# Fourth layer's attention: two PSUM banks for the max pass and three for the scores, in place of three and two

## The diff under test

The fourth layer's rings become banks 3 and 4 for maxes and 5, 6 and 7 for scores. As 64 score slots of a batch are no multiple of three, the score's bank is counted through all batches by a new helper. The third layer has 40 slots a batch and two score banks, so its banks stay as they were.

```diff
--- before.py
+++ after.py
@@ -604,12 +604,15 @@
             emptied(L, f"mr{g}", act.copy(L.nmT[:, g % 2, :], view))
 
 
+        def score_bank(L, b, n):
+            return L.ST[(b.index * NG * L.slots + n) % len(L.ST)]
+
         def pe_scores(pe, L, b, g, i):
             Qx, Kx = copy_of(L.Qx, b), copy_of(L.Kx, b)
             if i == 0:
                 pe.wait_ge(L.nmrow.sem, L.nmrow.at(b, 16 * (g + 1)))
             n = g * L.slots + i
-            st = L.ST[n % len(L.ST)]
+            st = score_bank(L, b, n)
             pe.wait_ge(L.st_free.sem, L.st_free.at(b, n + 1 - len(L.ST)))
             for j, kb, c in L.blocks[i]:
                 h = g * HG + j
@@ -2262,10 +2265,10 @@
 
 
         def layer3():
-            mx_banks = [bank[3], bank[4], bank[7]]
+            mx_banks = [bank[3], bank[4]]
             L = attention_plan(3, False, ["xnT", "k", "q", "v", "merit", "h1"],
                                ["pt0", "pt1", "h0", "pt2", "pt3", "mix", "aT", "out"],
-                               mx_banks, [bank[5], bank[6]], 8, None, True, copies=NHALF)
+                               mx_banks, [bank[5], bank[6], bank[7]], 8, None, True, copies=NHALF)
             s = lambda name, k, before=0: Signal(sem(f"{name}3"), k, before)
             L.scale, L.shrink = 1.0, inverse_scale[:]
             L.shifted = carve([P, HANKEL])
```

## The program it belongs to

```python
q = split_heads(x @ Wq + bq); k = split_heads(x @ Wk + bk); v = split_heads(x @ Wv + bv)
energy = jnp.einsum('bhqd,bhkd->bhqk', q, k)
energy = energy + bias[None]              # bias_table[clip(i - j + N - 1, 0, 248)]
att = jax.nn.softmax(energy / (scaling * temp), axis=-1)
out = jnp.einsum('bhqk,bhkd->bhqd', att, v)
return out.transpose(0, 2, 1, 3).reshape(B, N, C) @ Wp + bp
```

## The kernel as it stood

| | |
|---|---|
| time, median of 3 (lowest, highest) | 2467.57 us (2463.65, 2467.97) |
| profiled execution: own time, span | 2473.23 us, 2471.4 us |
| mean granted TensorE clock | 0.961 |
| PE busy over the span | 2204.7 us (89%) |
| DVE busy | 1552.6 us (63%) |
| ACT busy | 1251.9 us (51%) |
| from 1850 to 2440 us: PE, DVE, ACT busy | 545.60, 449.79, 361.98 of 590 us |
| the same stretch: granted TensorE clock, DMA share | 0.98, 0.16 |

### Profiler output for the unedited kernel

How to read it: one execution, slowest core, us unless ns; L and a number is a source line. 1 busy time by engine, 2 the same in 40 slices (tenths; PEclk the granted TensorE clock), 3 DMA queues, 4 the chain that set the end, 5 groups by cost and what they waited for, 6 DMA issues and landing times. The chain is left out here.

```text
span 2471.4 us, 45948 instructions
## 1 busy us (share of the span) xinstructions
PE 2204.7 (89%) x15686; PEld 1368.9 (55%) x15686; DVE 1552.6 (63%) x4383; ACT 1251.9 (51%) x2385; POOL 485.1 (20%) x527
## 2 busy tenths in 40 slices
PE   5899999999994799999996899989987999999998
PEld 3555555799993467667894344444453433444343
DVE  5788888111112588887432777777776777788773
ACT  3555555555543333332233455555553666666665
POOL 3444443000004444440002111111101000111100
PEclk8999999999996799999997699999998999999999
DMA  4222222587773101110563222111131111111110
GB/s 132 93 93 88 81 85 89 162 229 223 227 227 110 32 25 30 29 30 5 165 193 87 72 65 61 59 59 59 55 90 58 35 64 62 46 63 54 50 46 15
DMA packets 142985, 213.06 MB, mean 86 GB/s; under 512 B 23416, under 2 KB 96017, under 8 KB 142753
## 3 DMA queue, kind: packets, MB, share of 16 engines
q1 hardware_dynamic: 130544, 187.68, 24.9%
q0 software_dynamic: 10240, 20.99, 2.9%
q10 hardware_dynamic: 1968, 1.44, 0.2%
HBM read 157.98 MB, written 50.89 MB: 85 GB/s over the span
## 5 line engine op out<-in xcount | busy, mean ns | idle before, releaser
L639 ACT ACTIVATE arena<-bank 128x512 f32<-128x512 f32 x1152 | 669.3, 599 | 488.9 <-PE bank L629 296.0
L565 DVE TENSOR_REDUCE arena<-bank 128x1 f32<-128x512 f32 (+4 forms) x1216 | 718.6, 615 | 284.9 <-PE bank L554 172.7
L548 PE MATMUL bank<-arena 125*128 125x512 bf16 (+3 forms) x1536 | 463.7, 340 | 27.1 <-DVE arena L565 15.8
L618 PE MATMUL bank<-arena 128*128 128x512 bf16 (+3 forms) x1536 | 444.5, 330 | 22.2 <-DMA arena<-arena 12.0
L654 PE MATMUL bank<-arena 128*32 128x512 f32 (+3 forms) x3072 | 317.4, 496 | 0.8 <-ACT arena L639 0.7
L618 PEld LDWEIGHTS bank<-arena 128*128 128x128 bf16 x1536 | 139.1, 99 | 274.7 <-ACT arena L639 169.0
L971 POOL DMA_INDIRECT back_rows<-sorted_out,back_now x160 | 157.9, 987 | 509.1 <-issue 221.7
L548 PEld LDWEIGHTS bank<-arena 125*128 125x128 bf16 x1536 | 144.0, 100 | 182.0 <-DVE arena L565 99.3
L1254 ACT ACTIVATE arena<-bank,arena 128x256 f32<-128x256 f32 x316 | 130.2, 470 | 145.1 <-PE bank L1304 145.1
L1399 DVE TENSOR_TENSOR arena<-bank,arena 128x256 f32<-128x256 f32 x79 | 33.6, 425 | 268.2 <-PE bank L1075 268.2
L1075 PE MATMUL bank<-arena 128*128 128x128 f32 x1632 | 198.7, 276 | 0.3 <-ACT arena L1254 0.3
(11 more groups left out here) (269 smaller groups left out, 3385.4 us busy)
## 6 DMA issues: line engine op xcount, KB each, us to landing
arena<-k_parts SPq DMA_DIRECT2D x96, 288.0 KB
arena<-q_parts SPq DMA_DIRECT2D x96, 288.0 KB
arena<-in_L_ffn_w SPq DMA_DIRECT2D x79, 320.0 KB, 3.6
arena<-in_L_ffn_w SPq DMA_DIRECT2D x79, 258.0 KB, 2.8
arena<-sorted_in SPq DMA_DIRECT2D x102, 128.0 KB, 2.8
sorted_out<-arena SPq DMA_DIRECT2D x102, 128.0 KB, 3.5
arena<-in_L_ffn_w SPq DMA_DIRECT2D x23, 512.0 KB, 3.9
k_parts<-arena SPq DMA_DIRECT2D x24, 384.0 KB
```

Of the source, the lines that this page charges most:

```text
L548: ins = pe.matmul(mx[:, k * w:(k + 1) * w], Qx[0:KMAX, h, q * P:(q + 1) * P], Kx[0:KMAX, h, 0:w], start=(k == 0 or not L.causal), stop=not ...
L565: ins = dve.reduce_max(L.mx[:, g % 2, q, heads[0]:heads[-1] + 1], mx[:, 0:w * len(heads) - far].rearrange("p (j k) -> p j k", k=w - far), ...
L618: ins = pe.matmul(st[:, c:c + w], Kx[:, h, kb * P:(kb + 1) * P], Qx[:, h, T - w:T], start=(c == 0), stop=not (L.causal or far), skip_group ...
L639: act.activation(L.probs[:, n % L.PR, 0:w], st[:, 0:w], ACT.Exp, scale=L.scale).then_inc(L.st_free.sem, 1)
```

## Measured

Run time went up by 0.58%.

The changed kernel takes 2483.13 us (2481.36 to 2486.17, 4 runs), against 2467.77 us (2463.65 to 2470.54, 4 runs): 15.4 us more, ratio 1.0058, 95% interval 1.0044 to 1.0072. That is slower by 0.6%, inside the range forecast (2452 to 2500) and 7 us above its middle.

The account below looks back on a forecast made before the run. The prediction took the fourth layer to be bound by TensorE, stopping in program order at whichever bank is not free. Its terms, 10 - 6 + 15 - 10 = 9 us slower, gave 2476 us, range 2452 to 2500.

Parts of the forecast that it names:

- Light quads: Fourth layer, quads without bias matmuls: fourth max waits for VectorE's second reduction, 0 to 0.15 us more each, at most 10 us.
- Quads with bias matmuls: Fourth layer, quads whose maxes stand 0.6 us or more apart: gain perhaps 0.1 us each, 6 us in all.
- VectorE's side work: Fourth layer, normalising, splitting keys, parts of the maximum: waits for it about double with one max bank less, 15 us slower.
- ScalarE's side work: Fourth layer, copies and gelu: better covered with the third score bank, 10 us gained.
- The way to the other side: Fourth layer: VectorE's reductions keep up, 20 us of real ScalarE waits go with nothing in return, 2450 us; faster 0.28.

## Afterwards

### Why the prediction was right in direction and size, and where its terms missed

**Main cause.** The fourth layer lost its third bank for the max pass, and TensorE, whose order is fixed, now stops at a max until VectorE has reduced the one two back. With two max banks and the old two score banks the kernel took 2488.97 us against 2467.77 before. (An attend is the matmul with the values, one for each four scores.) Between the layer's first and last attend that is 17.8 us more; the third score bank brought back 6.1 of them, which leaves the 11.7 us of the changed kernel. With VectorE's reductions cut short (1.77 us for four, not 2.48) the same change made the kernel faster, 2445.3 against 2459.7 us. The Trainium skill's page "PSUM — Partial Sum Buffer", section "Engine vs sequencer instructions", says that matmuls start and complete in program order; the trace agrees, as the score behind a held-up max went out only at 2002.00, 0.23 us after that max, though the exponentials in front of it were done by 2001.88.

In what follows a quad is the stretch from one attend to the next, with four scores and four maxes. It is light if it has no bias matmuls, half-light if only half of it has them. The gelu stretch is the pair of quads in each batch where ScalarE does the gelu.

**Light quads: right.** The prediction said that with two banks the fourth max would wait for the second reduction, 0 to 0.15 us more in each quad without bias matmuls, at most 10 us in all. Measured: 3.10 us became 3.31, and the half-light quads went from 3.71 to 3.88; together 9.3 us, 0.9 of them in one quad where VectorE had other work between its reductions. The size per quad was a little short, because the prediction let the attend follow the second reduction by about 0.28 us. The changed trace shows 0.11 us from the reduction's end to the max and 0.32 us from the max to the attend, 0.43 in all. The Trainium skill's page "Perfetto Trace Analysis", section "Optimization Strategy", says that one gap repeated on the engine that should be saturated can mean too few buffers for the next tile; the trace agrees, with 0.63 and 0.48 us in front of the third and fourth max of such a quad.

**Quads with bias matmuls: wrong by 6 us.** They were to gain 0.1 us each from the third score bank. All quads outside the light ones and the gelu stretch changed by 0.0 us in total. One of them took 4.25 us before and 4.26 after, and its only waits for ScalarE before the change were 0.8 us behind an attend and 0.3 us ahead of the next. The third score bank gained 0.9 us there in all, in the last group of the last batch, where no maxes are left.

**VectorE's side work: wrong by about 14 us.** The prediction had the waits behind normalising and splitting keys grow by 15 us. The two quads per batch that hold most of it went from 6.09 to 6.09 and from 6.79 to 6.88 us, 0.8 us over the layer. With short reductions and three max banks the first of these took 5.57 us, so VectorE's work does hold it. But in the third batch VectorE was busy 12.24 of the pair's 13.56 us, and TensorE waited there 2.2 us for two of its side results and only 0.2 us at a max: such waits do not pass through the ring of max banks. The waits for VectorE did rise, from 25.3 to 82.7 us, but in the light quads and the gelu stretch.

**ScalarE's side work: half the size.** A gain of 10 us was forecast from better cover of gelu and copies; with two max banks kept, the third score bank brought 6.1 us, 5.3 of them beside the gelu.

**Left out: the burst, and the clock.** Next to the gelu the kernel pulls four maxes forward. With two banks that row of maxes lets TensorE go 0.66 us later, about one reduction. Where the granted clock was full, the gelu stretch took 9.70 us before, 10.36 with two max and two score banks and 9.93 in the changed kernel: 0.66 us lost with the max bank and 0.43 given back by the score bank, in each batch but the last. In one batch of the changed kernel the clock was 0.50 for 3.4 us, and the stretch took 1.6 us longer; no such fall stands in these stretches of the kernel before. So of the 2.5 us lost there, 1.6 are one fall of the clock, and whether the change of banks brings such falls is not shown.

Without the burst the two splits took 2480.6 and 2478.7 us, so there the change costs nothing in the timed runs. The light quads lost their 8.7 us all the same, and the gelu stretch gained 11.5. Of these, 8.0 come from the kernel with three and two banks: with no burst TensorE stood 1.78 us without a matmul beside the gelu, and in five of eight batches the clock was then 0.50 for 3.4 us, 1.6 us each. With three score banks it stood 1.02 us, and the clock fell in none of the first seven batches. At full clock the change would cost about 4.5 us without the burst and about 10 with it, an estimate from the batches without such a fall. So the burst does raise the loss, but most of the loss stands in the light quads.

**The sum.** Forecast 10 - 6 + 15 - 10 = 9 us; in the traces 9.3 in the light quads, 2.5 in the gelu stretch and nothing elsewhere, 11.7 in all; in the timed runs 15.4. That the sum came near was in part luck: VectorE's side work was set 14 us too high, the gains 10 us too high (16, measured 6), and the 7.7 us that the lost max bank cost in the gelu stretch, with some clock in it, were left out. Only the first term was right by its own.

**The way to the other side.** The prediction's rival, in which 20 us of waits for ScalarE go with nothing in return, needed a VectorE that keeps up. With short reductions it came out nearly so: 14.4 us less with the changed banks. What remains open is why the timed difference is 15.4 us and the traces' 11.7; the spread of single runs of one kernel (2462 to 2480 us for the kernel before, in one set) is wide enough for it.

### What to carry to other kernels

In this kernel a bank was worth most in the ring whose consumer was last to finish the run of tiles that TensorE issues between two other jobs. To find it, find the quad without other work, write down when the consumer frees bank k - n, and add the way from there to the next job. Waits in a table do not price a bank: with two max banks, the third score bank took 21.7 us of waits away (106.6 to 84.9 us) and brought 6.1 us; many others, like the 0.84 us behind each attend, lie behind a streaming matmul. A wait that leaves TensorE without work can also cost more than its length: look at the granted clock behind it before a difference is put down to the wait alone. And where a schedule has been shaped for a ring's depth (a burst of three or four tiles), the depth and the burst are best looked at together.

### What the runs showed of the hardware that was not expected

The same change was 15.4 us slower with a max's reduction at 0.62 to 0.69 us and 14.4 us faster with it at about 0.44: a few tenths of a us in one engine's instruction turned the worth of a PSUM bank around. The function table load beside the gelu took 1.28 us each time and came twice per batch, once for the gelu and once for the exponential after it, which is the hole that both burst and third score bank fill. Where TensorE stood 1.78 us in that hole, the granted clock then fell from 1.00 to 0.50 (2.4 to 1.2 GHz) for 3.4 us in five of eight batches, and after a wait just as long it stayed at 1.00 in the third; a fall made the two quads 1.6 us longer. The Trainium skill's page "ScalarE: Activation LUTs", section "What ACT_TABLE_LOAD costs", gives about 1283 ns for the load; the trace agrees, with 1283 ns in all eight of the gelu's loads.
